# Attention with queries owned in blocks of 64 on eight cores: fewer score columns, a third score bank, another start

## The chip, the cores and the metric

The kernel runs on the eight cores of one Trainium2 chip. A core has five engines that run side by side: TensorE (PE in the profile, PEld for its weight loads), VectorE (DVE), ScalarE (ACT), GpSimd (POOL) and SyncE (SP), which here only starts DMAs. PE writes to PSUM, eight banks of 128 partitions by 512 fp32 columns; the rest works on SBUF. Engines wait for each other by semaphores alone. The cores don't speak to each other. The metric is the device time in microseconds (us) of the slowest core.

## The reference

It computes one transformer layer over 4 sequences of 512 tokens with 128 features.

```
x = x + attention(layernorm(x))      # 16 heads of 8 features, causal mask, softmax, Wo, bo
x = x + ffn(layernorm(x))            # encoder, sigmoid, top-2 of 8 experts, decoder, layernorm
...
scores  = q @ k.T / sqrt(8);  scores[key > query] = -1e9
weights = softmax(scores);    ctx = weights @ v
```

Two cores share a sequence. Each holds all 512 keys of it and owns 256 of its queries, and computes those rows to the end.

## The kernel before, in words

**Ownership.** A core's input is its sequence reordered in four tiles of 128 tokens: own, other, own, other. Its queries are tiles 0 and 2, called query tiles 0 and 1. Query tile 0 can only see key tiles 0 and 1, query tile 1 sees all four. So a head has 256 score columns for each of key tiles 0 and 1 (both query tiles) and 128 for each of key tiles 2 and 3: 768 in all, with the keys on the partitions. The triangle inside an own tile is cut by POOL after the exponential; whether the other core's tile of a pair is visible differs by core, and comes as rows of the key stack (`k_rows`).

**Stages.** (1) layernorm of x, transposes (`xT`), k, q and v. k and q are split in three bf16 parts each (`k_parts`, `q_parts`). (2) The parts are stacked on partitions for one bf16 matmul a head (`ks`, `qs`). The first 6 heads are stacked by PE with selection matmuls (steps `ksel`, `qsel`) and copied from PSUM by DVE and ACT; the other 10 heads by 18 DMAs: 9 of k (7 from SP, 2 from ACT) and 9 of q (POOL). (3) For each pair of heads: `max` steps compute masked scores with the queries on the partitions and DVE takes the row maxima; `split` (POOL) splits the maximum in two bf16 parts; `negmax` turns them into rows of `qs` (PE, then a copy on ACT); `score` computes scores less maximum in units of one bank, X (key tiles 0 and 1 of a head) or Y (key tiles 2 and 3 of two heads); ACT takes the exponential (`px`, `py`); POOL masks; `pv` sums values with weights for a group of 4 heads, one key tile a step. (4) `ctx_out`, `ctx_tok`, `ctxT`: the sums leave PSUM, are divided and transposed. (5) Output projection and the expert network.

**Order.** All five engine programs walk one list, `schedule()`: `FIRST_PAIRS`, written by hand for pairs 0 to 3, then one turn of `ORDER` for each pair from 2 on, in which `max` runs two pairs ahead of `score` and `pv` two pairs behind. A turn's index is the pair of its `score` steps. An engine's queue is strictly in order. `fill` steps and `PADS` are matmuls on ones whose result nobody reads.

**Banks.** Three (`ps_a`) for projections, `max` and `ffn_setup`; two (`ps_b`) for scores, so a unit waits for the exponential two units earlier; two (`ps_v`) for weighted sums, one for each half of the heads; one (`ps_m`). `ffn_setup`, column sums of two weights for the second half, stands in turn 5. In stage 5 all but `ps_m` form a ring of seven, `ps_t`; its first user, `ctxT`, waits for all users of `ps_a0`.

**POOL's start.** Constants, mask, identity, the selection tables for `ksel` and `qsel`, then `selectors()` (tables `sel` and `number` for the gates), then the 9 DMAs of q.

Of the kernel before, what the change touches and what calls it, by code (L numbers as in the profile page):

```python
# [21 lines left out]
A_BANKS, B_BANKS, V_BANKS, M_BANKS = 3, 2, 2, 1  # L22
# [60 lines left out]
FILLS = (2, 14, 8, 0, 10, 2, 5)  # L83
# [25 lines left out]
def schedule():  # L109
# [4 lines left out]
    for turn in range(2, PAIRS + 2):  # L114
        for kind, part, ahead in ORDER:
# [26 lines left out]
def build(nc, a, out):  # L142
# [10 lines left out]
    with ExitStack() as ctx:  # L153
# [270 lines left out]
        def _(pool):  # L424
# [38 lines left out]
            def selectors():  # L463

                nc.gpsimd.memset(sel[:, :, :], 0.0).then_inc(sel_set, 1)
                nc.gpsimd.memset(gate[:, :, :, :], 0.0).then_inc(sel_set, 1)
                pool.wait_ge(sel_set, 2)
                for pair in range(E // 2):
                    for i in range(2):
                        strip = sel[STRIP * pair:STRIP * pair + STRIP, i, :]  # L470
                        pool.wait_ge(sel_set, 2 + 2 * pair + i)
                        nc.gpsimd.affine_select(out=strip, in_=strip, compare_op=ALU.not_equal, fill=0.5,
                                                base=-2 * pair - i, pattern=[[0, M]], channel_multiplier=1
                                                ).then_inc(sel_set, 1)
                pool.wait_ge(sel_set, 2 + E)
                for e in range(E):
                    nc.gpsimd.memset(number[:, :, e, :], float(e)).then_inc(sel_set, 1)

# [46 lines left out]
        def _(act):  # L525
# [7 lines left out]
            for s in steps:  # L533
# [34 lines left out]
                if kind == "score":  # L568
# [56 lines left out]
        def _(pe):  # L625
# [16 lines left out]
            for s in steps:  # L642
# [112 lines left out]
                if kind == "pv":  # L755
# [374 lines left out]
```

## Time and profile before

| | |
|---|---|
| three timed runs | 71.46, 71.76, 71.81 us |
| profiled execution | 71.71 us |
| span of its slowest core (7), first to last instruction | 70.0 us |
| spans of the eight cores | 67.7 to 70.0 us |
| mean granted clock of TensorE | cores 3 and 7: 0.968, 0.970; the others 0.986 to 1.000 |
| busy on core 7 | PE 57.8, DVE 37.7, ACT 40.2, POOL 26.0 us |
| POOL's cut of a triangle of 128 columns, mean | 292 ns |
| DVE's four copies of v | 0.88 us |
| w_ffn, the largest transfer | 1101 KB, 7.9 us from issue to landing |

The profiled execution took 1.7 us more than the span of its slowest core. Times in a timeline count from the start of a core's span. PE's busy time holds matmuls on ones as well as work, so its share says little; what bounds a stretch is read from who waits before each step.

### The profile page before, as it was taken

How to read it: one execution, taken by the hardware profiler on the slowest of the kernel's cores; microseconds unless marked ns; L12 is line 12 of the kernel's file. 1: busy time of each engine (PE TensorE's matmuls, PEld its weight loads, DVE VectorE, ACT ScalarE, POOL GpSimd, SP SyncE). 2: the span in 40 equal slices, each digit the busy share in tenths (PEclk: the TensorE clock that was granted, in tenths of full speed). 3: DMA queues.
4: the chain of work that ended last, by engine and by line, in shares of the span. 5: the costliest groups of instructions: out<-in, count | busy, mean ns of one | idle time of the engine just before them, and what ended most of it. 6: DMA issues, size and time to landing. Idle time of an engine off the chain costs nothing. (4 is left out here: it accounts for less than half of the span.)

```text
span 70.0 us, 1416 instructions; the slowest of 8 cores (67.7 to 70.0 us)
## 1 busy us (share of the span) xinstructions
PE 57.8 (83%) x471; PEld 34.6 (49%) x471; DVE 37.7 (54%) x141; ACT 40.2 (57%) x80; POOL 26.0 (37%) x90
## 2 busy tenths in 40 slices
PE   3983899979997686999999899969649979999600
PEld 2752679536563452435365435456437754464500
DVE  0089347859565498888675630330620098381460
ACT  2638258048558773698793997226994265603910
POOL 5999568991205243353855354300004000000000
PEclk9999757999999999999999999999999999999997
DMA  0795200455448810000000000000000000000002
GB/s 0 224 133 111 90 0 7 147 137 172 150 122 307 352 55 0 0 0 9 0 0 0 5 0 0 9 0 0 0 0 0 0 0 0 0 0 9 0 0 75
DMA packets 2707, 3.70 MB, mean 53 GB/s; under 512 B 492, under 2 KB 2276, under 8 KB 2548
## 3 DMA queue, kind: packets, MB, share of 16 engines
q1 hardware_dynamic: 1820, 2.94, 14.4%
q0 software_dynamic: 432, 0.37, 2.1%
q10 hardware_dynamic: 448, 0.30, 1.5%
q8 instruction: 4, 0.07, 0.3%
q14 instruction: 3, 0.02, 0.2%
HBM read 2.37 MB, written 0.13 MB: 36 GB/s over the span
## 5 line engine op out<-in xcount | busy, mean ns | idle before, releaser
L967 DVE CUSTOM_DVE_ANT_0 masked_scores<-ps_a,mask 128x512 bf16<-128x512 f32 (+1 forms) x32 | 16.8, 556 | 6.2 <-PE ps_a L627 5.9
L574 ACT ACTIVATE px<-ps_b 128x512 f32<-128x512 f32 x16 | 9.3, 596 | 4.7 <-PE ps_b L627 4.5
L627 PE MATMUL ps_v<-ones 128*128 128x256 bf16 x61 | 9.4, 309 | 1.1 <-DVE ones L903 1.1
L627 PE MATMUL ps_b<-qs,ks 102*128 102x256 bf16 (+1 forms) x64 | 9.1, 247 | 1.3 <-ACT qs L567 0.7
L627 PE MATMUL ps_a<-ks,qs 102*128 102x512 bf16 (+1 forms) x32 | 8.9, 329 | 0.4 <-DVE qs L386 0.4
L627 PEld LDWEIGHTS ps_v<-ones 128*128 128x128 bf16 x61 | 6.7, 111 | 2.6 <-DVE ones L903 1.1
L627 PEld LDWEIGHTS ps_b<-qs,ks 102*128 102x128 bf16 x64 | 4.8, 97 | 5.2 <-ACT qs L567 2.0
L529 ACT ACT_TABLE_LOAD x5 | 6.4, 1283 | 1.4 <-PEq L1103 1.3
L497 POOL TENSOR_SCALAR_AFFINE_SELECT px<-px 128x128 f32<-128x128 f32 x16 | 4.7, 292 | 6.5 <-ACT px L574 6.4
L312 POOL DMA_DIRECT2D qs<-q_parts x9 | 5.3, 597 | 0.2 <-issue 0.2
L574 ACT ACTIVATE py<-ps_b 128x512 f32<-128x512 f32 x8 | 4.8, 598 | 0.5 <-PE ps_b L627 0.3
L627 PE MATMUL ps_v<-px,vp 128*32 128x256 f32 x64 | 4.9, 390 | 0.0
L567 ACT CAST qs<-ps_m 4x512 bf16<-4x512 f32 x7 | 4.0, 578 | 1.2 <-PE ps_m L627 1.0
L506 POOL CAST mx_parts<-mx 128x4 bf16<-128x4 f32 x8 | 1.5, 189 | 8.5 <-DVE mx L967 8.5
L627 PEld LDWEIGHTS ps_a<-ks,qs 102*128 102x128 bf16 x32 | 2.7, 96 | 3.8 <-issue 3.1
L521 POOL TENSOR_TENSOR x_all<-x,rows 128x256 f32<-128x256 f32 x1 | 0.7, 722 | 8.0 <-ACT x L588 8.0
L497 POOL TENSOR_SCALAR_AFFINE_SELECT py<-py 128x256 f32<-128x256 f32 x8 | 3.3, 407 | 1.0 <-ACT py L574 1.0
L384 ACT CAST ks<-ps_b 96x512 bf16<-96x512 f32 x3 | 1.7, 582 | 3.0 <-PE ps_b L627 3.0
L630 PE MATMUL ps_a<-ident,xn 128*128 128x128 f32 x6 | 1.2, 287 | 2.7 <-DVE xn L894 2.7
L606 ACT ACTIVATE spikes<-ps_a,w_ffn 128x256 f32<-128x256 f32 x3 | 1.4, 474 | 3.4 <-PE ps_a L627 3.4
L627 PE MATMUL ps_v<-py,vp 128*32 128x128 f32 x64 | 3.2, 283 | 0.0
L627 PE MATMUL ps_a<-ones 128*128 128x256 bf16 x18 | 3.1, 274 | 0.0
(151 smaller groups left out, 104.2 us busy)
## 6 DMA issues: line engine op xcount, KB each, us to landing
w_ffn<-in_w_ffn SPq DMA_DIRECT2D x1, 1101.0 KB, 7.9
ks<-k_parts SPq DMA_DIRECT2D x7, 80.0 KB
qs<-q_parts POOLq DMA_DIRECT2D x9, 40.0 KB, 3.2
rows<-in_rows SPq DMA_DIRECT2D x1, 260.0 KB, 6.0
ks<-in_zeros SPq DMA_DIRECT2D x1, 240.0 KB
w_attn<-in_w_attn SPq DMA_DIRECT2D x1, 193.0 KB, 3.9
ks<-k_parts ACTq DMA_DIRECT2D x2, 80.0 KB
x_all<-in_x SPq DMA_DIRECT2D x1, 128.0 KB, 2.8
```

Of the source, the lines that this page charges most:

```text
L312: eng.dma_start(tile[first:first + GAP * (DK - 1) + 1:GAP, EARLY:, :], parts[0:LATE * DK, part, :]).then_inc(done, 16)
L384: o = copy(ks[0:ENDS, i, :], ps[0:ENDS, :])
L497: nc.gpsimd.affine_select(out=v, in_=v, compare_op=ALU.is_ge, fill=0.0, base=0, pattern=[[0, v.shape[1]], [1, P]], channel_multiplier=-1). ...
L506: nc.gpsimd.tensor_copy(mx_parts[:, pair, :, :, 0], v).then_inc(nm_split, 1)
L521: nc.gpsimd.tensor_tensor(x_own, x1[:, :, :], ln_b.unsqueeze(1).to_broadcast([P, TQ, D]), ALU.add).then_inc(x1_lnb, 1)
L529: nc.scalar.activation(unused[:, n:n + 1], eps[:, :], function)
L567: nc.scalar.copy(*max_rows(s[1], ps)).then_inc(freed(s), 1)
L574: nc.scalar.activation(dst, ps_b[m % B_BANKS][:, :], ACT.Exp, scale=QSCALE).then_inc(probs, 1)
L606: nc.scalar.activation(spikes[:, c, :], ps[:, 0:NQ], ACT.Tanh, bias=bias[:, c:c + 1], scale=0.5).then_inc(freed(s), 1)
L627: return nc.tensor.matmul(*args, start=start, stop=stop)
L630: return nc.tensor.transpose(dst, src, unit[0:src.shape[0], 0:src.shape[0]])
L967: o = nc.vector.tensor_tensor_reduce(out=masked_scores[:, h0 + n, c:c + w], in0=ps[:, w * n:w * n + w], in1=mask[:, c:c + w], scale=1.0, s ...
```

## The change

Queries are owned in blocks of 64 (`BLOCK`): a core owns four of a sequence's eight blocks, and each tile of 128 keys holds one own and one other block. Key tile kt is seen by own blocks kt to 3 only, so a head has 256, 192, 128 and 64 score columns: 640. `x_own` gets a buffer of its own and two more DMAs on SP, ahead of `rows` and `w_ffn`. POOL's cuts of a triangle become 64 partitions by 2 or 4 blocks of 64 columns. `ps_b` has three banks and `ps_v` one: `pv` of group 2 waits until ACT has copied the sums of groups 0 and 1. `sel` and `number` come as columns of `w_ffn` (1181 KB). POOL waits for the normalized x before it makes mask, identity and selection tables. Fills before the first `ksel` go from 14 to 6, those before `ctxT` from 8 to none; two pads go from 4 to 2. `ffn_setup` moves from turn 5 to behind `ctx_tok` of the second half. `FIRST_PAIRS` is written anew, and DVE's copies of v move behind its first two stacking copies.

```diff
-A_BANKS, B_BANKS, V_BANKS, M_BANKS = 3, 2, 2, 1
+A_BANKS, B_BANKS, V_BANKS, M_BANKS = 3, 3, 1, 1
+BLOCK = P // 2
-FILLS = (2, 14, 8, 0, 10, 2, 5)
+FILLS = (2, 6, 0, 0, 10, 2, 5)
-FIRST_PAIRS = (("ksel", 0), ("ksel", 1), ("qsel", 0), ("qsel", 1), ("max", 0, 0), ("ksel", 2), ("max", 0, 1),
+FIRST_PAIRS = (("ksel", 0), ("ksel", 1), ("qsel", 0), ("qsel", 1), ("v_out",), ("ksel", 2), ("qsel", 2), ("max", 0, 0),
...
-PADS = {("max", 1, 0): 2, ("max", 1, 1): 4, ("max", 1, 2): 4, ("max", 2, 0): 2, ("max", 2, 1): 2, ("max", 2, 2): 2,
+PADS = {("max", 1, 0): 2, ("max", 1, 1): 2, ("max", 1, 2): 2, ("max", 2, 0): 2, ("max", 2, 1): 2, ("max", 2, 2): 2,
         ("max", 3, 0): 2}
-SETUP_AFTER = ("score", 5, 0)
...
-                steps += {("pv", G // 2, 0): [("ctx_out", 0)], ("pv", G - 1, 0): [("ctx_tok", 0)]}.get(s, [])
+                steps += {("pv", G // 2 - 1, KT - 1): [("ctx_out", 0)], ("pv", G - 1, 0): [("ctx_tok", 0)]}.get(s, [])
...
-    steps += [("ctx_out", 1), ("ctx_tok", 1)]
+    steps += [("ctx_out", 1), ("ctx_tok", 1), ("ffn_setup",)]
...
-        x_own = x_all[:, 0:KT:2, :]
+        x_own = sb("x_own", [P, TQ, D])[:, :, :]
...
+            for u in range(2):
+                sp.dma_start(x_own[BLOCK * u:BLOCK * u + BLOCK, :, :], own[u, 0]).then_inc(x_own_in, 16)
             sp.dma_start(rows[:, :], a["rows"].partition_broadcast(P)).then_inc(rows_in, 16)
             sp.dma_start(w_ffn[:, :], a["w_ffn"]).then_inc(ffn_in, 16)
...
                 pool.wait_ge(mask_set, 2)
+                pool.wait_ge(xn_ready, KT)
...
-                    own = mask[:, S - NQ * t:S - NQ * t + P]
-                    nc.gpsimd.affine_select(out=own, in_=own, compare_op=ALU.is_ge, fill=MASKED, base=0,
-                                            pattern=[[-1, P]], channel_multiplier=1).then_inc(mask_set, 1)
+                    c = S - NQ * t
+                    for u in range(2):
+                        own = mask[BLOCK * u:BLOCK * u + BLOCK, c + P * u:c + P * u + BLOCK]
+                        pool.wait_ge(mask_set, 3 + 3 * t + u)
+                        nc.gpsimd.affine_select(out=own, in_=own, compare_op=ALU.is_ge, fill=MASKED, base=0,
+                                                pattern=[[-1, BLOCK]], channel_multiplier=1).then_inc(mask_set, 1)
+                    pool.wait_ge(mask_set, 5 + 3 * t)
+                    nc.gpsimd.memset(mask[0:BLOCK, c + P:c + NQ], MASKED).then_inc(mask_set, 1)
...
-            selectors()
...
-                    nc.scalar.activation(dst, ps_b[m % B_BANKS][:, :], ACT.Exp, scale=QSCALE).then_inc(probs, 1)
+                    if what == "X":
+                        dst, src = px[:, h, 0:7 * BLOCK], ps[:, 0:7 * BLOCK]
+                    else:
+                        dst = py[:, h:h + 2, 0:3 * BLOCK]
+                        src = ps[:, :].rearrange("p (h t) -> p h t", h=2)[:, :, 0:3 * BLOCK]
...
-                            last = unit(ps[:, NQ * kt:NQ * kt + NQ], h, slice(P * kt, P * kt + P), slice(0, NQ))
+                            last = unit(ps[:, NQ * kt:NQ * kt + NQ - BLOCK * kt], h, slice(P * kt, P * kt + P),
+                                        slice(BLOCK * kt, NQ))
...
-                    if g == 2 and i == 0:
-                        pe.wait_ge(s_freed[2], len(ring_s) // S_BANKS)
+                    if g == G // 2 and i == 0:
+                        pe.wait_ge(ctx_sb, 1)
...
-                if kind == "v":
-                    ps = full(dve, s)
+                if kind == "v_out":
+                    ps = full(dve, ("v",))
```

PE at the start of the score stage, before: from the fills ahead of the first `ksel` on (`ps_v<-ones` is a fill, `k_parts,same` a ksel, `q_parts,shift` a qsel, `ks,qs` a max).

```order
L627 MATMUL ps_v<-ones 128x256 x14
L627 MATMUL ps_b<-k_parts,same 32x512 x6
L627 MATMUL ps_v<-q_parts,shift 96x256 x6
L627 MATMUL ps_a<-ks,qs 128x512
L627 MATMUL ps_b<-k_parts,same 32x512 x3
L627 MATMUL ps_a<-ks,qs 128x512
L627 MATMUL ps_b<-q_parts,shift 96x256 x3
L627 MATMUL ps_a<-ks,qs 128x256 x2
```

The same place on PE in the change:

```order
L624 MATMUL ps_v<-ones 128x256 x6
L624 MATMUL ps_b<-k_parts,same 32x512 x6
L624 MATMUL ps_b<-q_parts,shift 96x256 x3
L624 MATMUL ps_v<-q_parts,shift 96x256 x3
L624 MATMUL ps_b<-k_parts,same 32x512 x3
L624 MATMUL ps_b<-q_parts,shift 96x256 x3
L624 MATMUL ps_a<-ks,qs 128x512
L624 MATMUL ps_b<-k_parts,same 32x512 x3
L624 MATMUL ps_a<-ks,qs 128x512
```

Head 2 is now stacked ahead of the first max, and eight fills are gone.

PE where the scores of pair 2 are reached, before (`qs,ks` is a score unit, `identb,mx_parts` a negmax, `ps_a<-ones` a pad): from the first score of pair 1 to its Y unit and the next pair's negmax.

```order
L627 MATMUL ps_b<-qs,ks 128x256 x2
L627 MATMUL ps_a<-ones 128x256 x2
L627 MATMUL ps_a<-ks,qs 128x512
L627 MATMUL ps_b<-qs,ks 128x256 x2
L627 MATMUL ps_a<-ones 128x256 x2
L627 MATMUL ps_a<-ks,qs 128x256 x2
L627 MATMUL ps_b<-qs,ks 128x128 x4
L627 MATMUL ps_a<-ones 128x256 x2
L627 MATMUL ps_a<-ks,qs 128x512 x2
L627 MATMUL ps_m<-identb,mx_parts 4x128 x2
```

The same place in the change; the 512-column max of head 5 is no longer in it, since it stands ahead of the first score of pair 1:

```order
L624 MATMUL ps_b<-qs,ks 128x256
L624 MATMUL ps_b<-qs,ks 128x192
L624 MATMUL ps_a<-ones 128x256 x2
L624 MATMUL ps_a<-ks,qs 128x256 x2
L624 MATMUL ps_b<-qs,ks 128x256
L624 MATMUL ps_b<-qs,ks 128x192
L624 MATMUL ps_a<-ones 128x256 x2
L624 MATMUL ps_a<-ks,qs 128x512
```

PE at the end of attention, before (`ident,cu` is ctx_tok, `ident,ctok` is ctxT):

```order
L627 MATMUL ps_v<-px,vp 32x256 x8
L630 MATMUL ps_m<-ident,cu 128x128 x2
L627 MATMUL ps_v<-ones 128x256 x8
L630 MATMUL ps_a<-ident,ctok 128x128 x2
L627 MATMUL ps_m<-x_all,ident 128x256
```

And in the change:

```order
L624 MATMUL ps_v<-px,vp 32x256 x4
L624 MATMUL ps_v<-px,vp 32x192 x4
L627 MATMUL ps_m<-ident,cu 128x128 x2
L624 MATMUL ps_a<-ones,w_ffn 128x1 x2
L624 MATMUL ps_a<-w_ffn,ones 128x128 x2
L627 MATMUL ps_a<-ident,ctok 128x128 x2
```

`ffn_setup` stands where the fills stood, and takes bank `ps_a0`, which `ctxT` takes next.

## Rows read from the trace of the kernel before

**Rows 1.** Stretches of core 7: from:to, length, busy (instructions) of PE, PEld, DVE, ACT, POOL; clock, DMA share, GB/s

```profile
5.00:7.00 2.00, 0.68 (x5) 0.36 (x4) 1.93 (x5) 1.76 (x3) 1.94 (x7) 1.00 0.58 110
7.00:9.00 2.00, 1.68 (x6) 1.23 (x7) 0.57 (x3) 0.63 (x2) 1.22 (x6) 0.70 0.24 79
```

**Rows 2.** The same view of core 4

```profile
5.00:9.00 4.00, 2.88 (x14) 1.63 (x13) 2.56 (x7) 2.62 (x6) 3.15 (x12) 1.00 0.49 83
```

**Rows 3.** Timeline of core 7: start, us, what [idle before <-releaser]; normalizing x

```profile
5.03 0.99 DVE L894 TENSOR_SCALAR xn<-x_all,mv,rs 128x128 f32<-128x128 f32 x2
...
6.13 1.11 DVE L894 TENSOR_SCALAR xn<-x_all,mv,rs 128x128 f32<-128x128 f32 x2
6.22 0.52 POOL L450 COPY shift<-identb 128x144 bf16<-128x144 bf16 x1
```

**Rows 4.** Timeline of core 5, DVE: the same, and the last third part of k

```profile
5.55 0.60 DVE L894 TENSOR_SCALAR xn<-x_all,mv,rs 128x128 f32<-128x128 f32 x2
...
9.99 0.45 DVE L945 TENSOR_TENSOR k_parts<-k_rest,k_parts 128x256 bf16<-128x256 f32 x1
```

**Rows 5.** Timeline of core 7: fills, last third part of k, first ksel

```profile
11.58 1.69 PE L627 MATMUL ps_v<-ones 128*128 128x256 bf16 x14
...
12.09 0.42 DVE L945 TENSOR_TENSOR k_parts<-k_rest,k_parts 128x256 bf16<-128x256 f32 x1
...
13.20 0.61 PE L627 MATMUL ps_b<-k_parts,same 128*32 128x512 bf16 x6
```

**Rows 6.** Timeline of core 7: first scores of pairs 0, 1, 2, and the second maximum of pair 2

```profile
20.82 0.60 PE L627 MATMUL ps_b<-qs,ks 102*128 102x256 bf16 x4
...
23.58 0.39 PE L627 MATMUL ps_b<-qs,ks 102*128 102x256 bf16 x2 [0.55 <-ACT qs L567]
...
24.45 0.69 DVE L967 CUSTOM_DVE_ANT_0 masked_scores<-ps_a,mask 128x512 bf16<-128x512 f32 x1 [0.68 <-PE ps_a L627]
...
27.61 0.39 PE L627 MATMUL ps_b<-qs,ks 102*128 102x256 bf16 x2
```

**Rows 7.** Timeline of core 7: turn 4

```profile
33.16 0.39 PE L627 MATMUL ps_b<-qs,ks 102*128 102x256 bf16 x2
...
33.48 0.64 PE L627 MATMUL ps_v<-px,vp 128*32 128x256 f32 x8
...
34.28 0.38 PE L627 MATMUL ps_b<-qs,ks 102*128 102x256 bf16 x2
...
34.70 0.60 ACT L574 ACTIVATE px<-ps_b 128x512 f32<-128x512 f32 x1 [0.48 <-PE ps_b L627]
...
35.32 0.58 ACT L567 CAST qs<-ps_m 4x512 bf16<-4x512 f32 x1
```

**Rows 8.** Timeline of core 7: ffn_setup in turn 5

```profile
36.36 0.50 PE L627 MATMUL ps_a<-ones,w_ffn 128*128 128x1 f32 x4
...
37.34 0.42 PE L627 MATMUL ps_v<-py,vp 128*32 128x128 f32 x8
...
37.59 0.28 DVE L957 SCALAR_TENSOR_TENSOR rows<-rows,ps_a 128x128 f32<-128x128 f32 x1
```

**Rows 9.** Timeline of core 7: the end of attention

```profile
39.57 0.60 ACT L574 ACTIVATE py<-ps_b 128x512 f32<-128x512 f32 x1
...
39.92 0.64 PE L627 MATMUL ps_v<-px,vp 128*32 128x256 f32 x8
...
45.67 0.37 ACT L577 COPY cu<-ps_v 128x256 f32<-128x256 f32 x1 [1.55 <-PE ps_v L627]
...
47.43 0.41 PE L630 MATMUL ps_a<-ident,ctok 128*128 128x128 f32 x2
```

**Rows 10.** Timeline of core 5: q's DMAs, w_ffn's issue, PE ahead of the first stacked head

```profile
11.14 5.30 POOL L312 DMA_DIRECT2D qs<-q_parts  x9 [0.21 <-issue]
...
15.03 0.43 SPq L416 DMA_DIRECT2D w_ffn<-in_w_ffn  x1
...
24.33 0.59 PE L627 MATMUL ps_a<-ks,qs 102*128 102x512 bf16 x2 [0.96 <-issue]
```

More of the change, by code:

```diff
@@ L198, in build @@
         w2 = column(w_ffn, FFN, "w2").rearrange("p (e m) -> p e m", e=E)
+        sel = column(w_ffn, FFN, "sel")
+        number = column(w_ffn, FFN, "number").rearrange("p (t e i) -> p t e i", t=TQ, i=2)
         x_all = sb("x_all", [P, KT, D])
-        x_own = x_all[:, 0:KT:2, :]
+        x_own = sb("x_own", [P, TQ, D])[:, :, :]
         st1 = sb("st1", [P, KT, 6])
@@ L414, in _ @@
                 stack(sp, ks, k_parts, 2, copy, stacked)
+            own = a["x"].rearrange("(t u two r) d -> u two r t d", u=2, two=2, r=BLOCK)
+            for u in range(2):
+                sp.dma_start(x_own[BLOCK * u:BLOCK * u + BLOCK, :, :], own[u, 0]).then_inc(x_own_in, 16)
             sp.dma_start(rows[:, :], a["rows"].partition_broadcast(P)).then_inc(rows_in, 16)
@@ L461, in padded_values @@
                     nc.gpsimd.memset(v[:, :, GH * n:GH * n + GH, c:c + 1], 1.0).then_inc(vp_set, 1)
[L463 to L477, printed above, removed]
             padded_values()
@@ L515, in _ @@
                 if s == ("score", 4, NU - 1):
+                    nc.gpsimd.memset(gate[:, :, :, :], 0.0).then_inc(gate_zeroed, 1)
                     pool.wait_ge(ffn_in, 16)
@@ L1092 @@
     rows = np.concatenate([f["bo"], f["b_dec"], f["ln_g"], f["ln_b"], f["br"]])
+    sel = np.zeros((P, 2, M), np.float32)
+    for e in range(E):
+        sel[STRIP * (e // 2) + e, e % 2] = 0.5
+    sel = sel.reshape(P, 2 * M)
     w_ffn = np.concatenate([
@@ L1097 @@
         f["b_enc"].reshape(HC, P).T, f["b_c2s"].reshape(HC, P).T,
-        np.concatenate([f["b_s2c"], f["b_s2c"]]).reshape(-1, 1), f["bv"].reshape(-1, 1)], axis=1)
+        np.concatenate([f["b_s2c"], f["b_s2c"]]).reshape(-1, 1), f["bv"].reshape(-1, 1), sel,
+        np.tile(np.repeat(np.arange(E, dtype=np.float32), 2), (P, TQ))], axis=1)
     q_rows = np.zeros((END_ROWS, NQ), np.float32)
-    q_rows[MAX_ROWS, 0:P] = q_rows[MAX_ROWS + 1, P:NQ] = 1.0
+    for i in range(KT):
+        q_rows[MAX_ROWS + i, BLOCK * i:BLOCK * i + BLOCK] = 1.0
     x = f["embeddings"]
@@ L1105 @@
     for core in range(CORES):
-        order = TILE_ORDER[core % 2]
-        tiles = x[core // 2].reshape(KT, P, D)
+        own, other = OWN[core % 2], OWN[1 - core % 2]
+        blocks = x[core // 2].reshape(2 * KT, BLOCK, D)
         k_rows = np.zeros((END_ROWS, 2, S), np.float32)
@@ L1111 @@
             k_rows[M_PARTS * head:M_PARTS * head + M_PARTS, head] = -1.0
-        if order[1] > order[0]:
-            k_rows[MAX_ROWS, :, P:2 * P] = MASKED
-        if order[3] > order[2]:
-            k_rows[MAX_ROWS + 1, :, 3 * P:4 * P] = MASKED
-        maps.append({"x": np.concatenate([tiles[t] for t in order]), "w_attn": w_attn, "rows": rows, "w_ffn": w_ffn,
+        for i in range(KT):
+            if other[i] > own[i]:
+                k_rows[MAX_ROWS + i, :, P * i + BLOCK:P * i + P] = MASKED
+        maps.append({"x": np.concatenate([blocks[b] for pair in zip(own, other) for b in pair]), "w_attn": w_attn, "rows": rows, "w_ffn": w_ffn,
                      "zeros": np.zeros((1, LATE * S // 2), np.float32),
@@ L1125 @@
     for core in range(CORES):
-        for i in range(TQ):
-            t = TILE_ORDER[core % 2][2 * i]
-            y[core // 2, P * t:P * t + P] = results[core]["out"][P * i:P * i + P]
+        for i in range(KT):
+            b = OWN[core % 2][i]
+            y[core // 2, BLOCK * b:BLOCK * b + BLOCK] = results[core]["out"][BLOCK * i:BLOCK * i + BLOCK]
     return y
```

68 lines of the change are left out of this document (33 added, 35 removed).

## Prediction

> **What bounds the kernel now.** First the spans of the cores, since the slowest sets the time: 67.7 to 70.0 us. Then, core by core, the timeline of the start: the cores differ there and hardly after it. On core 7 the two pairs of normalizing products take 0.99 and 1.11 us [rows 3], on core 5 a pair takes 0.60 [rows 4]. PE starves meanwhile: 0.68 us busy in 2.00, and in the next stretch its granted clock is 0.70 [rows 1], between 1.2 and 2.4 GHz. Core 4 with 2.88 busy in 4.00 keeps 1.00 [rows 2]. So core 7 has the last part of k at 12.51, core 5 at 10.44 [rows 4, 5]. Next come 14 fills, which end about 13.27, and only then the first selection matmul at 13.20 [rows 5]: k has waited 0.7 us for matmuls that compute nothing. From there to the first score of pair 2 at 27.61 are 14.41 us of short chains through PE, DVE, POOL and ACT [rows 6]. In the turns PE goes from step to step with hardly a wait [rows 7]. Where its maxima run out, the chains bound again [rows 9].
>
> **The start.** With POOL waiting for xn, DVE has the port to itself. Pairs at core 5's 0.60: the first ends at 5.63, the second at about 6.34 instead of 7.24: -0.9. If it isn't POOL that delays DVE the gain is 0. POOL worked in both cores' stretches, so I can't exclude that; but core 7's second pair ran beside POOL's copies [rows 3], and core 5's was over before they began.
> PE then idles less. From xn to the last part of k, core 7 needs 12.51 - 7.24 = 5.27, core 5 10.44 - 6.15 = 4.29: -1.0 if the clock stays up on all cores, 0 if one still drops.
> The fills now end at about 11.58 + 6 x 0.12 = 12.3, before k does; ksel follows k by some 0.1: -0.6 (bounds 0 and -0.7).
> POOL's chain behind xn is seven dependent steps of mask and identity, of 0.3 to 0.4 each with the wait (0.29 for a cut, table; bounds 2.0 and 0.52 x 7 = 3.6 [rows 3]), then a memset and two copies, up to 0.52 each. It is done some 4 us after xn, at 10.3, just as k is. The first q DMA is issued then, not later than core 5's 11.14 [rows 10]. Its work now lies beside DVE's subtractions of the k parts. The Trainium skill (SBUF — State Buffer, Who interferes with whom) says that a DVE instruction with two SBUF inputs contends with a GpSimd instruction that reads SBUF. By row, such a subtraction takes 0.45 beside POOL on core 5 and 0.42 on core 7 [rows 4, 5], so the rule would cost 0.03 as seen. The worst case by rows is one whole POOL copy, 0.52, ahead of it. I take +0.1, bounds 0 and +0.5.
>
> **The order up to pair 2's scores.** Head 2 is stacked ahead of the first max, so ACT and PE don't wait for DVE; DVE pays with v's copies (0.88 us, table) behind its stacking, and the first maximum comes only 0.2 sooner against k. Then PE issues back to back. From ksel to the first score: 20.82 - 13.20 = 7.62 before. Four pads less are 4 x 0.11 = 0.4; the rest of the rearranging I put at 0.3: 6.9. From there to pair 1's score the way is three exponentials and a copy, 2.76 before, 0.1 less. Pair 1's to pair 2's took 27.61 - 23.58 = 4.03 [rows 6]. In it DVE did a 512-column maximum at 24.45, 0.66 to the next, and two of 256. The first of these now lies ahead of pair 1's score, and score (0,2) no longer waits 0.47 for a bank. So that maximum goes: -0.7. Together -1.5; since so many short waits rarely all close, I take -1.3 (bounds -0.5 and -1.8).
> POOL can't split pair 0's maxima before its ninth DMA is issued, at 10.3 + 5.3 = 15.6. That is 0.5 late for the earliest use and is in the sum.
>
> **The turns 2 to 5.** Columns: in a turn X units lose 2 x 64, the Y unit 128. 14 fills of 256 columns last 1.69 us [rows 5], 0.11 each without the last one's run-out, and 256 columns are what goes: 0.11. Weighted sums: 0.64 for 256 columns, 0.42 for 128 [rows 7, 8], so 0.11 for each 64 less, if it goes on so below 128 (bound: nothing there). One step a turn is narrower: 0.11. So PE wins 0.21 a turn. The other loop is score, sums, max, score (33.16 to 34.28, 1.12), then 0.42 to the exponential, 0.62, and 0.60 to the end of the copy: 2.76 [rows 7]. It shrinks by 0.10 where the sums are wide and bounds the turns with narrow sums. So 0.2 and 0.1 in turn, four turns: -0.6 (bounds -0.3 and -0.85). ffn_setup leaves: the sums in turn 5 start 0.98 behind its first matmul [rows 8], against 0.1 without it: -0.9.
> The third bank is worth nothing in the turns: there PE doesn't wait for an exponential.
>
> **The end of attention.** One bank for sums is the price of the third for scores. pv (2,0) ran at 39.92; now it waits for ACT's copy. ACT is busy with pair 5's Y at 39.57 [rows 9], for 0.5; then copies 0.37. So pv starts at 40.5: +0.6. Behind it on PE stand score (6,1), the last negmax and pair 7's scores; all shift, less 0.15 that shorter exponentials and the third bank give back, and the last sums are 0.1 shorter. Net +0.35 (bounds 0 and +0.6).
> ctxT was at 47.43, 1.76 behind ctx_out [rows 9]. Now setup lies between. ctxT waits for bank ps_a0, that is for DVE's reading of setup's sums, at line 957 of before. In turn 5 that ended at 37.87, 1.5 after setup's first matmul [rows 8]. PE can start it about 0.7 behind ctx_out; 0.7 + 1.5 + 0.1 = 2.3 to 2.4, against 1.76: +0.6 (bounds +0.3 and +0.8). The fills that went there cost nothing while setup keeps PE busy.
>
> **What costs nothing.** x_own's two DMAs, each of 64 KB, are issued ahead of w_ffn, and w_ffn, 7.9 us from issue to landing (table), is first used by POOL in turn 4, at about 32, and would be in by 26. POOL's cuts have half the partitions and the same columns. The second half of the kernel is unchanged but for banks; cover gone there is 0, at most +0.3 for a bank's wait.
>
> **Sum.** Start: -0.9 - 1.0 - 0.6 + 0.1 = -2.4. Order: -1.3. Turns: -1.5. End: +0.95. Together -4.25. The slowest core is then the one whose x lands last, up to 0.2 behind core 7's: +0.2. Against the profiled 71.71 that gives 67.7; against the median of 71.76 the same.
>
> **Rivals.**
> A. *One core still drops its clock.* For it: two of eight did, and the fills are fewer. Against: what starved PE goes. That core keeps the 1.0: 68.7. Chance 0.2.
> B. *q's DMAs get stuck behind w_ffn.* On core 5, where the start was quick, w_ffn was issued at 15.03, before POOL's last q DMA (11.14 + 5.30 = 16.44), and PE waited 0.96 to 24.33 for a stacked head [rows 10]. Now heads 6 and up are wanted at about 21.5. Against: POOL's issue now ends at 15.6 and w_ffn's moves behind x_own to about 16, so the order is turned round. If it happens all the same at core 5's time, 24.4 - 21.5 = 2.9, of which half was slack: about 69.2. Chance 0.1. The Trainium skill (DMA: Bandwidth & Descriptors, Issuing engines are not separate DMA queues) has transfers of all issuing engines interleave on the same 16 DMA engines; the row on core 5 agrees.
> C. *It hardly does what it says.* POOL is not what slows DVE, and PE's chain at the start hides behind ACT: -0.9, -1.0 and half of the order's 1.3 fall away: 70.3. Chance 0.06.
> D. *Slower.* One mechanism: POOL's selection tables, moved behind xn, are late. It costs from the point where POOL's chain takes over 4.2 us from xn: then ksel waits for `shift_set`, and everything behind it, the q DMAs too; the sign turns at 8.3. At 8.5 us, twice my estimate, the start loses 4.3 and the kernel takes 72.0. For it: only the length of ten POOL steps that are not in the trace in this form. Chance 0.04.
>
> **How the numbers follow.** Forecast 0.6 (67.7, own range 66.9 to 68.4), A 0.2, B 0.1, C 0.06, D 0.04. The range holds 8 in 10: 66.8 to 69.4, which takes in A and most of B. This kernel's measurement tells 0.5%, 0.36 us, from no change. Faster: forecast, A, B and nearly all of C, 0.94; same 0.02; slower 0.04.
>
> **What would show it.** xn's pairs at 0.6 on every core; clocks of 0.99 and more from 7 to 11.5 us; ksel within 0.15 of the last part of k; pair 2's first score at about 23.6, 10.3 to 10.5 from it to pair 6's; a PE wait for `cu` of about 0.6 ahead of pv (2,0); ctxT some 2.4 behind the last ctx_out. Wrong if a wait stands ahead of the first ksel or of max (3,0), if one core's clock is under 0.98, or if the score stage starts early and pair 2 doesn't.

## The result, and the profile after

The changed kernel takes 67.52 us (median of 4 runs, 67.33 to 68.89), the kernel before 71.78 in the same session: a ratio of 0.943, interval 0.936 to 0.950. Forecast were 67.7, own range 66.9 to 68.4. The profiled execution is its slowest run, 68.89 us, and its core 0 is a case by itself, so the stages are read on core 7, as before.

The cores of the changed kernel: span and mean granted clock.

```profile
core 0: 67.1 us, clock 0.964
...
core 7: 66.1 us, clock 1.000
```

Timeline of core 7, DVE from the second half of x on (start, length, what, and idle time before it with its releaser):

```profile
4.81 0.48 DVE L882 BATCH_NORM_STATS2 st<-x_all 128x6 f32<-128x128 f32 x2 [0.77 <-DMA x_all<-in_x]
...
5.60 0.60 DVE L890 TENSOR_SCALAR xn<-x_all,mv,rs 128x128 f32<-128x128 f32 x2
...
6.31 0.60 DVE L890 TENSOR_SCALAR xn<-x_all,mv,rs 128x128 f32<-128x128 f32 x2
...
10.79 0.59 DVE L941 TENSOR_TENSOR k_parts<-k_rest,k_parts 128x256 bf16<-128x256 f32 x1
```

Both pairs of normalizing products take 0.60, against 0.99 and 1.11 [rows 3]. Core 7 gains less than that in position, since the second half of x landed late in this execution: DVE waited 0.77 for it and took it up at 4.81, for 4.27 before. The last part of k ends at 11.38. PE on the same core, from the fills to the first scores and to pair 2:

```profile
10.15 0.82 PE L624 MATMUL ps_v<-ones 128*128 128x256 bf16 x6
11.43 0.61 PE L624 MATMUL ps_b<-k_parts,same 128*32 128x512 bf16 x6 [0.46 <-DVE k_parts L941]
...
16.88 0.27 PE L624 MATMUL ps_m<-identb,mx_parts 128*4 128x128 bf16 x2 [0.22 <-POOL mx_parts L499]
...
18.32 0.55 PE L624 MATMUL ps_b<-qs,ks 104*128 104x256 bf16 x4
...
23.13 0.27 PE L624 MATMUL ps_m<-identb,mx_parts 128*4 128x128 bf16 x2 [0.80 <-POOL mx_parts L499]
23.34 0.82 PE L624 MATMUL ps_a<-ks,qs 104*128 104x512 bf16 x4
24.07 0.37 PE L624 MATMUL ps_b<-qs,ks 104*128 104x256 bf16 x2
...
25.93 0.27 PE L624 MATMUL ps_m<-identb,mx_parts 128*4 128x128 bf16 x2 [0.41 <-POOL mx_parts L499]
```

Now PE waits 0.46 for k, where k used to wait for the fills [rows 5]. The waits to note are those for POOL's split maxima at 23.13 (negmax 2) and 25.93 (negmax 3). The second is new. The first is not: negmax 2 waited 0.72 in the kernel before. But there one more maximum stood ahead of it on PE, so DVE had work meanwhile and ran into it without idle time. Before, core 7:

```profile
26.41 0.69 DVE L967 CUSTOM_DVE_ANT_0 masked_scores<-ps_a,mask 128x512 bf16<-128x512 f32 x1
...
26.66 0.27 PE L627 MATMUL ps_m<-identb,mx_parts 128*4 128x128 bf16 x2 [0.72 <-POOL mx_parts L508]
```

And the end of attention in the changed kernel, PE:

```profile
35.01 0.37 PE L624 MATMUL ps_b<-qs,ks 104*128 104x256 bf16 x2 [0.29 <-ACT qs L559]
35.79 0.64 PE L624 MATMUL ps_v<-px,vp 128*32 128x256 f32 x8 [0.41 <-ACT cu L574]
...
41.93 0.50 PE L624 MATMUL ps_a<-ones,w_ffn 128*128 128x1 f32 x4
...
43.54 0.41 PE L627 MATMUL ps_a<-ident,ctok 128*128 128x128 f32 x2 [0.55 <-DVE rows L953]
```

The first sums of group 2 wait 0.41 for `cu`, and `ctxT` waits 0.55 for DVE's reading of ffn_setup's sums. Put together, core 7 before and after (starts of the named steps; "cu" is ACT's second copy of sums, "cT" its copy of `ctxT`):

| stretch of core 7 | before | after | change | forecast |
|---|---|---|---|---|
| start to xn's end | 7.24 | 6.91 | -0.33 (x 0.54 late) | -0.9 |
| xn to last part of k | 5.27 | 4.47 | -0.80 | -1.0 + 0.1 |
| to the first ksel | 0.69 | 0.05 | -0.64 | -0.6 |
| ksel to pair 2's first score | 14.41 | 12.64 | -1.77 | -1.3 |
| to pair 6's first score | 11.99 | 10.94 | -1.05 | -1.5 |
| to cu | 6.07 | 6.16 | +0.09 | +0.35 |
| cu to cT | 2.21 | 2.82 | +0.61 | +0.6 |
| cT to ACT's last square root | 18.56 | 18.56 | 0 | 0 |

The sum is -3.9, as the spans say (70.0 to 66.1). The total came out near the forecast partly by luck: two misses of opposite sign, -1.77 for -1.3 and -1.05 for -1.5, cancel.

### The profile page after: what moved, and what is told of

Its sections match the earlier page's. It is cut to its first block and busy times, and to the rows that moved or that the text cites. A ratio compares the mean times of both kernels' runs of the same rounds, so it can differ in the third digit from the quotient of the medians.

```text
span 67.1 us, 1360 instructions; the slowest of 8 cores (65.2 to 67.1 us)
## 1 busy us (share of the span) xinstructions
PE 54.3 (81%) x451; PEld 32.7 (49%) x451; DVE 36.6 (55%) x141; ACT 38.2 (57%) x80; POOL 24.3 (36%) x77
## 5 line engine op out<-in xcount | busy, mean ns | idle before, releaser
L571 ACT ACTIVATE px<-ps_b 128x448 f32<-128x448 f32 x16 | 8.5, 545 | 4.8 <-PE ps_b L624 4.7
L624 PE MATMUL ps_a<-ks,qs 104*128 104x512 bf16 (+1 forms) x32 | 8.9, 330 | 0.0
L624 PE MATMUL ps_b<-qs,ks 104*128 104x256 bf16 (+1 forms) x64 | 8.1, 234 | 0.8 <-ACT qs L559 0.8
L624 PEld LDWEIGHTS ps_b<-qs,ks 104*128 104x128 bf16 x64 | 4.6, 97 | 4.2 <-ACT qs L559 1.9
L489 POOL TENSOR_SCALAR_AFFINE_SELECT px<-px 64x128 f32<-64x128 f32 x16 | 4.6, 287 | 3.7 <-ACT px L571 3.1
L624 PE MATMUL ps_v<-px,vp 128*32 128x256 f32 (+1 forms) x64 | 4.5, 363 | 0.4 <-ACT cu L574 0.4
L571 ACT ACTIVATE py<-ps_b 128x384 f32<-128x384 f32 x8 | 3.9, 492 | 0.5 <-PE ps_b L624 0.4
L624 PE MATMUL ps_a<-xT,w_attn 128*128 128x256 f32 x6 | 2.9, 651 | 1.2 <-DMA w_attn<-in_w_attn 1.2
L489 POOL TENSOR_SCALAR_AFFINE_SELECT py<-py 64x256 f32<-64x256 f32 x8 | 3.3, 409 | 0.7 <-ACT py L571 0.4
L624 PE MATMUL ps_v<-py,vp 128*32 128x128 f32 (+1 forms) x64 | 2.9, 258 | 0.0
```

What stands on the lines that cost most here:

```text
L571: nc.scalar.activation(dst, src, ACT.Exp, scale=QSCALE).then_inc(probs, 1)
L624: return nc.tensor.matmul(*args, start=start, stop=stop)
```

## The experiments

Times are medians; the kernel before measured 71.68 to 71.73 beside them. ACT's copy of pair p's negated maxima into `qs` serves as a mark for turn p; from the first ksel to mark 2 it is 12.0 us in the changed kernel, then 2.80, 2.91, 2.69, 2.54 from mark to mark, and 6.79 from mark 6 to cu. These lengths hold within 0.02 on every core, but for the first, which is 11.73 on some. On core 7 of the kernel before they are 13.77, then 2.79, 2.76, 2.79, 3.65, and 6.70.

**The changed kernel again.**

> The changed kernel itself, timed beside the three that follow. Theory: 67.4 us with no core's clock under 0.98, spans of 65.2 to 65.8; a quick execution has no slow start on any core. Rival: a core drops its clock in most executions (as cores 3 and 7 did before), then about 68.5.

67.81 us (67.50 to 68.57), ratio 0.958 (0.951 to 0.964). Pairs of 0.60 on all eight cores again, spans 65.2 to 65.7 but for core 6 with 66.5, where x landed late. From xn's end to the first score it takes 11.3 to 11.5 on every core, so what differs from core to core in this run arises almost wholly ahead of xn's end. In the kernel before two cores lost another 1.0 behind it, at the lower clock.

**All columns back.**

```
-  ps[:, NQ*kt : NQ*kt + NQ - BLOCK*kt] ... slice(BLOCK*kt, NQ)
+  ps[:, NQ*kt : NQ*kt + NQ]            ... slice(0, NQ)      # and the like for Y, exponentials and sums
```

> Scores, exponentials and sums over 768 columns a head as before, on the changed kernel; columns of keys that a block can't see are then summed in unmasked, so this leaves out their mask. Theory: PE sets the turns, each of the four loses 0.1 to 0.2, pair 0 and 1 lose 0.1, the end of attention 0.25: +0.9, 68.3. Rival: PE has slack behind ACT's chain, and it costs 0.3 or less.

69.09 us (69.04 to 69.28), ratio 0.980. The columns added are not masked, so the sums take in what they shouldn't; the time is that of 768 columns. Marks 2 to 6 grow by 0.58, which is the forecast 0.6 for the turns; but the start grows by 0.27, and from mark 6 to cu it is 7.26, +0.47. The prediction gave the end 0.25 of this and the start 0.1. So fewer columns are worth about 1.3, not 0.95.

**The order of the first pairs as before**, with its pads.

```
-FIRST_PAIRS = (("ksel", 0), ("ksel", 1), ("qsel", 0), ("qsel", 1), ("v_out",), ("ksel", 2), ("qsel", 2), ("max", 0, 0), ...
+FIRST_PAIRS = (("v_out",), ("ksel", 0), ("ksel", 1), ("qsel", 0), ("qsel", 1), ("max", 0, 0), ("ksel", 2), ...
```

> FIRST_PAIRS and PADS as before, v's copies ahead of DVE's stacking copies; all else as changed. Theory: from the first ksel to pair 2's first score it takes 14.2 again instead of 12.6, since maxima stand behind stacking and score (0,2) ahead of max (2,0): +1.3 to +1.6, 68.9. Rival: three banks and narrower exponentials made most of that gain, and the order 0.5 or less: 67.9.

68.66 us, ratio 0.972. From ksel to mark 2 it is 13.47, +1.45; turn 3 is 2.54 instead of 2.91 and turn 2 2.69 instead of 2.80, -0.48. So the order gives 1.45, which with the columns' 0.27 makes nearly the 1.77 of the table, and takes 0.48 back in the next two turns: 1.0 in all, and the medians differ by 0.9 to 1.1.

**negmax of pair 2 behind the two maxima of pair 3.**

```
-               ("negmax", 2), ("max", 3, 1), ("max", 3, 2), ("split", 3))
+               ("max", 3, 1), ("max", 3, 2), ("split", 3), ("negmax", 2))
```

> In the hand-written order negmax 2 stands behind max (3,1), max (3,2) and split 3 instead of ahead of them. Theory: in the changed kernel turn 2 is 0.45 longer than the other wide turns because max (3,1) and (3,2) are queued on PE behind negmax 2, which waits 0.8 for POOL; DVE idles, pair 3's split is late, and PE waits 0.4 for it in turn 2. So this saves 0.4: 67.0, with turn 2 at 2.8 from its first score to the next turn's. Rival: turn 2 is bound by DVE's six maxima in a row whatever their order, and nothing changes.

67.18 us (66.97 to 68.15), ratio 0.952. In the changed kernel PE reaches negmax 2 before POOL has split the maxima, as before, and two `max` steps instead of one queue behind it, so DVE has nothing to do. DVE, changed kernel, core 7:

```profile
22.27 0.69 DVE L963 CUSTOM_DVE_ANT_0 masked_scores<-ps_a,mask 128x512 bf16<-128x512 f32 x1
...
23.76 0.69 DVE L963 CUSTOM_DVE_ANT_0 masked_scores<-ps_a,mask 128x512 bf16<-128x512 f32 x1 [0.80 <-PE ps_a L624]
```

With the two steps ahead of it, DVE and PE of this run read:

```profile
21.57 0.69 DVE L963 CUSTOM_DVE_ANT_0 masked_scores<-ps_a,mask 128x512 bf16<-128x512 f32 x1
...
22.18 0.69 DVE L963 CUSTOM_DVE_ANT_0 masked_scores<-ps_a,mask 128x512 bf16<-128x512 f32 x1
...
22.43 0.27 PE L624 MATMUL ps_m<-identb,mx_parts 128*4 128x128 bf16 x2 [0.33 <-POOL mx_parts L499]
...
24.75 0.27 PE L624 MATMUL ps_m<-identb,mx_parts 128*4 128x128 bf16 x2
```

DVE goes from maximum to maximum, and negmax 3 no longer waits 0.41. Turn 2 is 2.69, turn 3 2.54: -0.48, about what the forecast had too much (0.45).

**ffn_setup back in turn 5.**

```
+                if steps[-1] == ("score", 5, 0):
+                    steps.append(("ffn_setup",))
-    steps += [("ctx_out", 1), ("ctx_tok", 1), ("ffn_setup",)]       # FILLS: 8 ahead of ctxT again
+    steps += [("ctx_out", 1), ("ctx_tok", 1)]
```

> ffn_setup back in turn 5 and the eight fills back ahead of ctxT; all else as changed. Theory: the move was worth +0.9 in the turns and -0.6 behind ctx_out, net 0.3 in its favour, so this takes 67.7: turn 5 is 0.9 longer, and the way from ctx_out to cT is 2.2 instead of 2.8. Rival: in the turns PE has slack by now, so turn 5 grows by under 0.6, and this is as fast or faster, 67.2 to 67.4.

67.96 us (67.83 to 68.25), ratio 0.962. Turn 5 is 3.46, +0.92; cu to cT is 2.21 again, -0.61. Both terms of the forecast (-0.9, +0.6) are shown. The net of 0.3 is too small for the medians to tell (67.81 against 67.96).

**ffn_setup behind norm2.** A third place: while DVE and ACT do the second layernorm, PE otherwise runs fills. Its sums also go to a bank of the ring `ps_t` instead of `ps_a0`.

```
-steps += [("rstd2",), ("norm2",), ("x1T",) ...
+steps += [("rstd2",), ("norm2",), ("ffn_setup",), ("x1T",) ...       # FILLS: 8 ahead of ctxT again
```

> ffn_setup behind norm2, where PE waits 1.1 us for xn2, in the ring of seven banks and not in ps_a0; the eight fills ahead of ctxT are back. Theory: what made ctxT late is only the bank ps_a0, which DVE frees after reading setup; without it ctx_out to cT is 2.2 again and nothing is added behind norm2: -0.6, 66.8. Rival: the wait only moves, setup (1.2 us on PE behind ten fills) makes x1T late by 0.2 to 0.6, and the time stays at 67.2 to 67.4.

66.95 us (66.86 to 67.34), ratio 0.949: 0.6 to 0.9 faster than the change. Core 7, PE at the same place:

```profile
40.98 0.41 PE L627 MATMUL ps_m<-ident,cu 128*128 128x128 f32 x2 [0.58 <-ACT cu L574]
41.23 1.04 PE L624 MATMUL ps_v<-ones 128*128 128x256 bf16 x8
42.22 0.41 PE L627 MATMUL ps_a<-ident,ctok 128*128 128x128 f32 x2
...
44.84 0.39 PE L624 MATMUL ps_a<-ones,w_ffn 128*128 128x1 f32 x3
```

cu to cT is 2.20 and cT to the last square root 18.56 as before: the sums cost nothing there. The change had taken them off one busy stretch and put them on the path of another. Place and bank changed together here, so this run doesn't tell whether another bank alone, at the change's place, would have done as well.

**Two banks for scores, two for sums.**

```
-A_BANKS, B_BANKS, V_BANKS, M_BANKS = 3, 3, 1, 1
+A_BANKS, B_BANKS, V_BANKS, M_BANKS = 3, 2, 2, 1
```

> Two banks for scores and two for sums again, ctx_out back behind pv (2,0); blocks, start and order as changed. Theory: score (0,2) waits for an exponential again (0.3 to 0.5 ahead of pair 1's scores), pv (2,0) doesn't wait for ctx_out (0.45 less at the end); the trade is worth nothing: 67.2 to 67.6. Rival: three banks carry the gain ahead of pair 2, and this takes 67.8 to 68.3.

67.31 us (67.11 to 68.33), ratio 0.951. Mark 0 to mark 1 is 3.02 instead of 2.91: that is all that the third bank gives. From mark 6 to cu it is 6.31 instead of 6.79: 0.48 is its price. PE, core 7:

```profile
34.25 0.37 PE L624 MATMUL ps_b<-qs,ks 104*128 104x256 bf16 x2 [0.30 <-ACT qs L559]
34.54 0.64 PE L624 MATMUL ps_v<-px,vp 128*32 128x256 f32 x8
35.11 0.36 PE L624 MATMUL ps_b<-qs,ks 104*128 104x256 bf16 x2
```

The 0.41 that stood ahead of the sums is gone. The trade of banks is a loss of 0.37.

**POOL doesn't wait for xn.**

```
                 pool.wait_ge(mask_set, 2)
-                pool.wait_ge(xn_ready, KT)
```

> POOL doesn't wait for xn before mask, identity and tables; all else as changed. Theory: normalizing takes 0.8 to 1.1 a pair again on most cores instead of 0.60, xn is 0.5 to 0.9 late there, and on some cores the clock drops to 1.2 GHz behind it for 2 to 4 us: 68.3 to 69.2. Rival: DVE was slow for another reason (x's transfers still landing beside it); pairs stay at 0.60 and the time at 67.4.

67.14 us (66.99 to 67.82), ratio 0.954. I had expected slow pairs; they take 0.60 on every core, and no clock drops. The wait bought nothing here, and it costs: xn to k is 4.14 to 4.51 instead of 4.46 to 4.84, and ksel to the first score 6.6 on all cores instead of 6.9 on most. POOL and DVE of core 7 in this run:

```profile
4.98 0.61 POOL L443 TENSOR_SCALAR_AFFINE_SELECT mask<-mask 64x64 bf16<-64x64 bf16 x2
5.07 0.60 DVE L889 TENSOR_SCALAR xn<-x_all,mv,rs 128x128 f32<-128x128 f32 x2
5.65 0.20 POOL L446 MEMSET mask<- 64x128 bf16 x1
5.79 0.60 DVE L889 TENSOR_SCALAR xn<-x_all,mv,rs 128x128 f32<-128x128 f32 x2
...
6.80 0.59 POOL L450 MEMSET shift<- 128x600 bf16 x1
7.46 0.34 POOL L453 COPY same<-identb 128x192 bf16<-128x192 bf16 x1
```

POOL is at work all through both pairs, and they don't mind. The mask's longer chain has pushed the memset of `shift` and the copies behind xn by itself. So either POOL was never the cause, or it matters which of its instructions lie there.

**The kernel before, with POOL's wait alone.**

```
                 pool.wait_ge(mask_set, 2)
+                pool.wait_ge(xn_ready, KT)
```

> The kernel before with one line of the change: POOL waits for the normalized x ahead of the identity's select. Theory, the slow pairs of normalizing products come from what POOL did beside them in the kernel before: pairs 0.60 on all cores, no core under 0.98, xn to the last part of k 4.3 to 4.6; POOL's chain is short there (no dependent mask steps), done about 2.7 behind xn, so nothing waits for it, though selectors() and then the q DMAs come later: 70.5 to 70.9 against 71.7. Rival 1, the pairs stay at 0.8 to 1.1 on most cores: 71.5 or more, and the gain at the start has another source. Rival 2, the q DMAs, behind selectors(), get behind w_ffn on all cores and the first stacked head is late: 71.5 to 73.

73.32 us (72.08 to 74.67, 12 runs), ratio 1.016 (1.005 to 1.027): slower, by 1.6%. Its first half went as my theory said: pairs of 0.60 on all cores, xn to k 4.2 to 4.5, ksel at 10.9 to 11.6. So it is POOL's work that makes the products slow in the kernel before. Then the gain is lost twice. Core 0, POOL and PE:

```profile
8.97 2.86 POOL L473 TENSOR_SCALAR_AFFINE_SELECT sel<-sel 32x64 f32<-32x64 f32 x8 [0.20 <-POOL gate L467]
11.89 0.32 POOL L478 MEMSET number<- 128x4 f32 x8
12.43 5.31 POOL L312 DMA_DIRECT2D qs<-q_parts  x9 [0.21 <-issue]
17.78 0.19 POOL L507 CAST mx_parts<-mx 128x4 bf16<-128x4 f32 x1
...
18.31 0.27 PE L628 MATMUL ps_m<-identb,mx_parts 128*4 128x128 bf16 x2 [1.42 <-POOL mx_parts L509]
```

`selectors()` and nine q DMAs stand ahead of the first split, so negmax 0 waits 1.42, and ksel to the first score is 9.1 instead of 7.6. Second, on core 2 q's DMAs are issued until 18.0, three us after SP's issue of w_ffn at 14.65. PE of core 2 at the first stacked heads and the clock of that stretch (columns as in [rows 1]):

```profile
26.09 0.59 PE L628 MATMUL ps_a<-ks,qs 102*128 102x512 bf16 x2 [1.20 <-issue]
...
27.90 1.08 PE L628 MATMUL ps_v<-px,vp 128*32 128x256 f32 x8
```

```profile
24.00:26.00 2.00, 0.90 (x11) 0.57 (x8) 1.27 (x6) 1.20 (x2) 1.07 (x5) 1.00 0.04 15
26.00:28.00 2.00, 1.86 (x13) 0.64 (x17) 1.49 (x5) 0.58 (x1) 0.25 (x1) 0.95 0.00 0
28.00:30.00 2.00, 2.00 (x13) 0.47 (x13) 1.55 (x7) 0.61 (x2) 0.62 (x3) 0.50 0.00 0
```

PE waits 1.20 for the heads that come by DMA, is busy for 0.90 of 2.00 us, and then runs at 1.2 GHz from 28 to about 35: eight products of 256 columns take 1.08 instead of 0.64. This is rival B, in a kernel where its condition holds. The DMA packets agree that the transfers queue with w_ffn: on core 2 the last of q's ends at 25.2, 7 us behind its issue, and w_ffn has landed at 25.1; in the kernel before, core 7, where w_ffn is issued last (17.86), q's packets end at 19.1, 3 us behind their issue. Nor is it this execution alone: in eight of the twelve runs a core has a mean clock of 0.948 to 0.952 and a span of 71.3 or more. What makes the wait bearable in the change is argued and no run has it alone: `sel` and `number` come with w_ffn, which takes 4 us of POOL's work off the way.

**POOL's copies beside xn.** The run without the wait, with `shift`'s memset and both copies ahead of the mask's selects.

```
+                nc.gpsimd.memset(shift[:, :, :], 0.0)
                 pool.wait_ge(mask_set, 2)
-                pool.wait_ge(xn_ready, KT)
                 nc.gpsimd.affine_select(out=identb ...)
+                shifted_units()
                 for t in range(TQ): ...                       # the mask
```

> The changed kernel without POOL's wait, and with POOL's memset of shift and its two copies (same, shift) ahead of the mask's selects, so that they run at about 5.0 to 6.2, beside the products that normalize x. Theory, copies of POOL slow DVE there: the pairs of products take 0.8 to 1.1 again on the cores where they coincide, one or two cores lose clock, 68 to 69. Rival 1, only the long memset of shift or a chance alignment did it: pairs 0.60, and 67.1 like the kernel without the wait. Rival 2, DVE waits for nothing of POOL: then POOL's copies would be long instead (over 0.52).

67.14 to 69.03 us: in three of its four runs one or two cores are about 2 us longer than the rest, so no ratio is given. Core 4:

```profile
4.90 0.77 DVE L890 TENSOR_SCALAR xn<-x_all,mv,rs 128x128 f32<-128x128 f32 x2
5.25 0.34 POOL L455 COPY same<-identb 128x192 bf16<-128x192 bf16 x1
5.53 0.52 POOL L457 COPY shift<-identb 128x144 bf16<-128x144 bf16 x1
5.78 0.65 DVE L890 TENSOR_SCALAR xn<-x_all,mv,rs 128x128 f32<-128x128 f32 x2
```

On the cores where copies lie beside the first pair it takes 0.63 to 0.77, the second 0.64 to 0.65, and on core 0 the second, beside the copy to `shift`, 0.86: 0.2 in all on core 4, not the 0.9 of the kernel before. So neither theory holds as written. What the kernel before had there in addition are the memset of `shift` over 600 columns and those of `sel` and `gate`. Its rows tell more: the pairs end when POOL does, whenever they began. On cores 0, 1, 3, 4 and 7 the first pair starts at 4.96 to 5.25 and ends at 6.02 or 6.03, 0.14 behind the memset of `shift`. The second ends at 7.23 to 7.25, 0.15 behind the memset of `gate`, the last of four POOL instructions that follow each other without a break from 5.94 on. POOL of core 7 before:

```profile
5.28 0.60 POOL L445 MEMSET shift<- 128x600 bf16 x1
...
6.79 0.31 POOL L466 MEMSET gate<- 128x256 f32 x1
```

In this run the first pair of cores 4 to 7 ends at 5.67 or 5.68 in the same way, 0.08 behind the copy to `same`. So in the kernel before it is the memset of 600 columns that holds the first pair: beside it lie only selects, which core 5's first pair passed in 0.60, and a copy from 5.94 on. The second pair is held by the row of two copies and two fp32 memsets; the share of each stays open. On core 1 the projections took 2.60 us for 1.54 on core 4, a length of the lower clock, while the granted clock of that stretch reads 1.00; the rows don't settle that.

**14 fills again.**

```
-FILLS = (2, 6, 0, 0, 10, 2, 5)
+FILLS = (2, 14, 0, 0, 10, 2, 5)
```

> The changed kernel with 14 fills ahead of the first ksel again instead of 6. Theory, the fills stood in the way of k's last part: 8 x 0.12 = 0.96 more on PE, of which about 0.3 is slack, so ksel comes 0.5 to 0.65 behind the last part of k instead of 0.05, and the kernel takes 68.1 to 68.3. Rival, what bounds the start is not PE but the chain of stacking copies behind ksel, or POOL: ksel is late and the first scores are not, 67.5 to 67.8. Second rival, the six fills leave PE idle and cost clock: with 14 the worst clock rises and 67.5 or less.

67.90 us (67.70 to 68.22), ratio 0.947. ksel comes 0.37 to 0.63 behind the last part of k, for 0.05: that term is shown. But ksel to the first score is 6.61, for 6.90. Without the fills it is POOL, behind its wait and nine DMAs, that is late by 0.22 to 0.29 with pair 0's split (16.88 in the first fence of PE). So of the 0.6 gained, half went to the wait, and the difference in time, 0.1 to 0.4, is hardly more than the medians tell.

**Four edits together.** ffn_setup behind norm2, negmax 2 behind the maxima, two banks each, no wait of POOL.

> The changed kernel with four of the edits already timed one by one: ffn_setup behind norm2, negmax 2 behind the two maxima, two banks for scores and two for sums, POOL not waiting for xn. Alone each stood below the changed kernel's 67.6 to 67.8 by 0.8, 0.5, 0.4 and 0.5 us. Theory, each is a stretch of its own of the chain: they add up, 65.4 to 65.9, with ksel to negmax 3's copy as in the run without POOL's wait, negmax 3 to 4 at 2.55, negmax 6 to the copy of the second half's sums 6.3, from there to cT 2.2. Rival, they overlap: with score banks back at two the wait at the first unit returns behind the quicker start, and the shorter end finds PE busy: 66.3 to 66.7.

65.86 us (65.44 to 67.56), ratio 0.916 (0.910 to 0.923): faster than both kernels, by 1.7 to 2.0 against the change. All eight spans lie between 63.3 and 63.7. On core 0 from ksel to mark 2 it is 11.85, the turns are 2.69, 2.54, 2.69, 2.54, from mark 6 to cu 6.31, to cT 2.20, each as the single runs have it, alone or added up. By the stages of the single runs the four are worth 0.6 + 0.48 + 0.37 + 0.4 = 1.9, which is what came; by their medians it would have been 2.7. PE of core 0, the first sums of group 2 (no wait ahead of them) and the end of attention (no setup between):

```profile
33.73 0.64 PE L623 MATMUL ps_v<-px,vp 128*32 128x256 f32 x8
...
39.62 0.41 PE L626 MATMUL ps_m<-ident,cu 128*128 128x128 f32 x2 [0.58 <-ACT cu L573]
39.87 1.04 PE L623 MATMUL ps_v<-ones 128*128 128x256 bf16 x8
40.87 0.41 PE L626 MATMUL ps_a<-ident,ctok 128*128 128x128 f32 x2
```

## Why the prediction was right or wrong, point by point

- **xn's pairs, -0.9: size right, reason half wrong.** The pairs take 0.60 on all cores, and POOL's work did slow them (the kernel before with the wait). But the step "With POOL waiting for xn, DVE has the port to itself" named the wrong edit: without the wait they take 0.60 too, since the mask's six dependent steps had already moved the harmful instructions. A row was misread as well: core 5's second pair, until 6.15, wasn't over before POOL's copies began, at 6.04. Why core 5 escaped in the kernel before, though POOL did the same there at the same times, stays open in part. There the pairs began 0.2 earlier (4.84 for 5.03), and the memset of `shift` took 0.69 for 0.60: POOL waited, and not DVE. The Trainium skill (SBUF — State Buffer, Who interferes with whom) says that issue order, not the shape of the operation, decides who blocks. In the first pairs of the kernel before one of the two is indeed held and never both, but the recorded starts don't tell which: the second product of the first pair began at 5.10 on core 5 and at 5.08 on core 2, both ahead of the memset at 5.28, and took 0.34 on core 5 and 0.88 on core 2. Core 5's second pair doesn't fit either: it began at 5.55, inside that memset (5.29 to 5.98), and still took 0.60 [rows 4].
- **The clock, -1.0: right.** xn to k took 4.5 instead of 5.3 on core 7, and no core is under 0.984 in the profiled execution of the repeated run. The kernel before shows the same price: in the 37 runs of it beside the experiments, the 8 in which no core's mean clock is under 0.98 take 70.56 to 70.73, all others 71.46 or more. So about 1 of the 4.3 us that the medians differ by is this drop. Rival A did come in the profiled execution, by another way: on core 0 the weights of the projections landed late, PE waited 1.15 for them, and then ran at 0.50 until 11, for a span of 67.1.
- **POOL beside DVE, +0.1: too small.** The subtractions took 0.56 and 0.59 beside POOL's copies, against 0.42 to 0.45. From xn to k it is 4.46 for 4.25 on the cores before that kept their clock, 0.2, and for 4.14 at best in the run without the wait, 0.3. The bounds (0 to 0.5) held it.
- **Fills, -0.6: right where it was read (0.64), worth half of it.** The failed step is POOL's chain: "That is 0.5 late for the earliest use and is in the sum". It wasn't in the sum. POOL's late split took 0.29 back from ksel to the first score.
- **Order up to pair 2, -1.3: under-sized, -1.77.** By steps: ksel to the first score 0.73 less for 0.7, from there to pair 1's score 0.35 less for "0.1 less", to pair 2's 0.69 less for 0.7. So the mis-sized term is the middle one. In it ACT's three exponentials take 1.39 for 1.71, and with all columns back 0.24 of the 0.35 is gone: the columns' share at the start was put too low. The rest of the miss is the 0.2 that "since so many short waits rarely all close" took off the sum of 1.5, without a row to say so.
- **Turns 2 to 5, -1.5: missed, -1.05.** Columns (0.58 for 0.6) and ffn_setup (0.92 for 0.9) came as worked out. What failed is the silence on what the new order puts at its end: negmax 2 ahead of two maxima. Negmax 2 waited for POOL before as well (0.72, now 0.80), but now DVE idles in it for 0.80, and that made the new wait of 0.41 at negmax 3. The rows printed of the order stopped just short of the place.
- **The end: +0.95 expected, +0.70 found.** ctxT +0.61 for +0.6. pv (2,0): the bank costs 0.48 against the gross 0.6, and the narrower columns give back 0.47 where I had put 0.25; net +0.09 for +0.35 by the table.
- **The third bank "is worth nothing in the turns": right**, and 0.11 ahead of them.
- **The signs.** On core 7 ksel came 0.05 behind k, and ctxT 2.37 behind ctx_out for 2.4. Pair 2's first score was at 24.07 for 23.6, pair 6's 10.94 behind it for 10.3 to 10.5, and PE's wait for `cu` 0.41 for 0.6. Two of the signs of being wrong showed, by the letter. A wait of 0.46 stands ahead of the first ksel, but it is for k itself, as "before k does" implied. And core 0 has a clock of 0.964 in the profiled execution, which is rival A.
- **Rivals.** B didn't occur: first q DMA at 11.04, w_ffn issued at 17.41, behind the last of them, and no wait ahead of the stacked heads. Its mechanism is real. C didn't: the gain was full. D didn't: POOL's tables were there at 11.2, 4.3 behind xn, and PE was released by k and not by them; 4.2 was the forecast's point of decision, so this was closer than a chance of 0.04 sounds.

## What to carry to other kernels

An edit can be harmful in one kernel and merely useless in the next: making POOL wait cost 1.6 us by the medians (1.1 by the ratio) in the kernel that still had its tables to build, and wasn't needed in the one that had not. When an order written by hand is tightened, look at its last entries: an in-order queue turns one step that is reached too early into idle time for the engine behind the steps after it. A fixed piece of work (column sums, fills) belongs where its engine waits for others anyway, and a bank is worth what the waits for it show in the trace, here 0.11 us against 0.48.

## What the runs showed of the hardware that was not expected

- DVE's fp32 products of 128 columns from SBUF, 0.60 a pair alone, took 0.60 beside POOL's selects and a memset of 0.20, 0.63 to 0.86 beside its bf16 copies, and 0.99 in the kernel before beside a memset of 600 columns, 1.11 beside two copies and two fp32 memsets. A pair that is held ends 0.08 to 0.15 us behind the POOL instruction, or unbroken row of them, that holds it: five cores whose first pairs started within 0.29 us of each other ended them within 0.01.
- The sums scale on below 128 columns: eight products of 256, 192, 128 and 64 columns show 0.64, 0.53, 0.42 and 0.32 us.
- One wait of 1.2 us of PE in mid-kernel was followed by some 7 us at half clock (0.50 from 28 to 34, 0.84 from 34 to 36), and that core finished 3 us behind the others.
